# A graph network kernel: edge counts from every 16th destination, parameters on ScalarE's DMA queue, the preparing operations interleaved, and x plus h added body by body on GpSimd

## The chip, the cores and the metric

The kernel runs on one NeuronCore of one Trainium2 chip. The metric is the device time of one execution in microseconds (us). Engines are named as in the profile: PE is TensorE, DVE is VectorE, ACT is ScalarE, POOL is GpSimd and SP is SyncE; SPq and ACTq are the instruction queues of SP and ACT, from which DMA transfers are issued.

## What is computed

There are 6250 nodes with 96 features (x), and 100000 edges (src, dst), sorted by dst. Four graph layers follow one another. Each takes h = relu(layernorm(x)) and adds its result to x:

```python
h = jnp.maximum(_layernorm(x, axis=-1), 0.0)
x = x + _L0_gnn_ref(h, qW, kW, vW, src, dst)   # attention over edges; returns h + res
h = jnp.maximum(_layernorm(x, axis=-1), 0.0)
x = x + _L1_gnn_ref(h, src, dst, W, b)         # softmax-weighted messages
h = jnp.maximum(_layernorm(x, axis=-1), 0.0)
x = x + _L2_gnn_ref(h, edge_index)             # 10 steps of propagation
h = jnp.maximum(_layernorm(x, axis=-1), 0.0)
x = x + _L3_gnn_ref(h, edge_index, W1, b1, W2, b2)   # two graph convolutions
```

The change touches what precedes the attention of the first layer: loading, the first layer norm, and sorting the edges into buckets. The first layer returns h plus its sum, so that x becomes x + h + res; the kernel adds h to x early.

## The kernel before

The nodes lie as 49 tiles of 128 (TILES), the last one with 106. They are also 25 groups of 256 destination nodes (GROUPS). Seven tiles make a body; there are seven bodies (BODIES). X and H are 128 x 49 x 96 arrays of float32 in SBUF. The kernel is written in Bass: each engine's instructions stand in program order, and semaphores (`then_inc`, `wait_ge`) order the engines among each other. The code of a stage is given as one function for each engine.

`constants_and_loads` (line 137) makes constants on POOL, and issues all loads from SP: the destinations of all edges (`dall`, 125 x 800 integers, line 160), 48 tiles of X (line 161), the last tile of X (line 164, after a memset of that tile), three weights of the attention (line 167) and three weights and biases of later layers (lines 169 and 170).

`load_edges` (line 175) finds, for every group, the first edge whose destination is in it. Since dst is sorted, this is the number of edges with dst below 256 g. DVE counts for 13 of the 25 groups (line 202: compare all 800 columns, sum them) and ACT for 12 (line 234: a sign, summed). PE sums over the partitions (line 222), and DVE turns the sums into integers (lines 207 and 209), kept below 100000 - CAP, where CAP = 4608 is the number of edges that are loaded for a group; a group has 4000 on average. Then the edges of each group are loaded (line 226) from an address read from that result: the sources from SP, 25 loads, and the destinations from ACT, four after each turn of the layer norm.

The layer norm (class `Norm`, line 257) runs in the same function, body by body, in turns. In turn t, DVE scales body t-2 (lines 293 and 295), makes the variance of body t-1 (lines 281 and 283) and centers body t (lines 267, 269 and 271). ACT takes the root for body t-1 (line 288), squares body t (line 276), and issues its loads. DVE's first turn waits for both parts of X (line 210). At the end all engines wait for all edge loads and for the norm.

`bucket_edges` (line 586) comes next. It begins with `projection.units()` (line 493): from the squares of the attention's weights (line 496), their column sums on PE (line 498) and a root on ACT (line 505), powers of two are made that scale the weights, all on DVE in between (lines 500 to 523). The same function issues on POOL the addition of H to the whole of X (line 524) and a small memset (line 525). Then `vector()` prepares the edges (lines 643 to 661): the destination relative to the group, whether it is valid, the tile and the place in the tile of the source. It waits for a small iota `base` of POOL (line 739). After that comes the bucket loop with 25 groups (line 663), in which DVE compares, PE counts and places, and ACT copies results. Its first instruction is `bt` (line 697).

The bucket loop is followed by the attention (from about 345 us on), the message layer and the dense products with adjacency matrices that are streamed from HBM.

`general_layers` is the other branch of a test on the data, and isn't taken with these inputs; the change adapts a wait in it.

## Time and profile before

| | |
|---|---|
| median of 3 runs | 4294.57 us (4292.96 to 4298.17) |
| profiled execution, its own time | 4297.05 us |
| its span | 4295.7 us, 126142 instructions |
| busy | PE 3995.0 us (93%), DVE 1965.0 (46%), ACT 1457.2 (34%), POOL 598.2 (14%) |

The page's picture of the whole span, in 40 slices of 107 us, one digit for each (busy tenths; 9 is 90% or more):

```profile
PE   2668999999997999899999999999999999979898
...
DVE  8997999999998232322222222222222222251211
ACT  2226777777777000122222222222222222220100
POOL 1003656566662000000000000000000000000000
PEclk9778999999998999999999999999999999989999
DMA  1004554555554333265655656565666666546574
```

PEclk is the clock that TensorE was granted, in tenths of full speed. The stages are told apart by who is busy: the first three slices are loading, norm, preparation and the bucket loop; the next nine or so the attention, and from the fourteenth on the products with the adjacency matrices. In a row in order of time, the first number is the start in us from the start of the span, the second the time from the start of the first to the end of the last instruction of the row, `out<-in` names the buffers, then come the shapes (partitions x elements in a partition), `x4` is the number of merged instructions, and brackets tell how long the engine had been idle and what ended that.

### The profile page before, as it was taken

The page shows a single profiled execution, that of the slowest core. Times are in us where ns is not written, and L with a number is a line of the kernel's source. Part 1 is how long each engine was busy: PE and PEld are TensorE (multiplying, and loading weights), DVE is VectorE, ACT ScalarE, POOL GpSimd, SP SyncE. Part 2 cuts the span into 40 slices and gives each one's busy share as a digit, 9 for nine tenths or more (in the row PEclk, how much of TensorE's full clock was granted, in tenths as well). Part 3 has the DMA queues.
Part 4 walks back from the last instruction along what each step waited for, and adds up shares of the span by engine and source line. Part 5 has one row for each costly group of instructions (what it writes and reads, how often), then busy time and mean ns, then how long its engine had stood idle before and what let it go on. Part 6 is the DMA issues. An engine that isn't in the chain of part 4 may idle for free.

```text
span 4295.7 us, 126142 instructions
## 1 busy us (share of the span) xinstructions
PE 3995.0 (93%) x46462; PEld 3759.2 (88%) x46462; DVE 1965.0 (46%) x4522; ACT 1457.2 (34%) x4612; POOL 598.2 (14%) x701
## 2 busy tenths in 40 slices
PE   2668999999997999899999999999999999979898
PEld 1557999999995556699999999999999999979898
DVE  8997999999998232322222222222222222251211
ACT  2226777777777000122222222222222222220100
POOL 1003656566662000000000000000000000000000
PEclk9778999999998999999999999999999999989999
DMA  1004554555554333265655656565666666546574
GB/s 37 2 2 123 168 168 153 173 163 157 172 158 153 112 107 109 94 205 201 205 200 204 202 202 205 200 205 200 205 202 202 205 200 205 200 152 204 165 214 138
DMA packets 304057, 705.71 MB, mean 164 GB/s; under 512 B 32572, under 2 KB 228540, under 8 KB 303929
## 3 DMA queue, kind: packets, MB, share of 16 engines
q1 hardware_dynamic: 300328, 703.43, 50.6%
q8 instruction: 94, 1.54, 0.1%
q10 hardware_dynamic: 3600, 0.46, 0.1%
q14 instruction: 35, 0.28, 0.0%
HBM read 620.51 MB, written 83.32 MB: 164 GB/s over the span
## 4 chain that ended last, share of the span: by engine, by line
PE 71%; DVE 11%; issue 6%; POOL 4%; DMA 4%; ACT 1%; SPq 1%; ACTq 1%; DVEq 0%; POOLq 0%
PE sum L1539 46%; PE sum L1284 14%; PE sum3a L1284 4%; DMA rows<-slot_rows_d 3%; POOL sc L1006 2%; PE pk L1054 2%; DVE onerank L734 1%; POOL wv L1011 1%; PE pr L1076 1%; DVE qk L930 1%; DVE sc L937 1%; PE pq L1066 1%; DVE hT L949 1%; DVE hd L978 1%; DVE bt L697 1%
## 5 line engine op out<-in xcount | busy, mean ns | idle before, releaser
L1539 PE MATMUL sum<-y,ring 128*128 128x192 f16 x12005 | 994.7, 247 | 4.3 <-ACT y L1441 4.3
L1539 PEld LDWEIGHTS sum<-y,ring 128*128 128x128 fp8e4 x12005 | 993.4, 98 | 5.0 <-issue 4.5
L1539 PE MATMUL sum<-u2b,ring 128*128 128x192 f16 x12005 | 991.2, 246 | 0.0
L1539 PEld LDWEIGHTS sum<-u2b,ring 128*128 128x128 fp8e4 x12005 | 990.5, 98 | 0.0
L1284 PE MATMUL sum<-u,ring 128*128 128x385 f16 (+1 forms) x4802 | 614.1, 288 | 31.4 <-ACT u L1409 22.2
L1547 DVE TENSOR_TENSOR z<-lo,sum 128x96 f32<-128x96 f32 x490 | 124.7, 254 | 1120.0 <-ACT lo L1562 1119.5
L1284 PEld LDWEIGHTS sum<-u,ring 128*128 128x128 fp8e4 x4802 | 435.8, 98 | 200.1 <-issue 38.3
L1054 PE MATMUL pk<-kv,hT 128*128 128x192 f16 x4900 | 488.4, 247 | 22.5 <-DVE hT L949 15.4
L1054 PEld LDWEIGHTS pk<-kv,hT 128*128 128x128 f16 x4900 | 409.0, 99 | 32.0 <-DVE hT L949 15.1
L1139 ACT ACTIVATE kvs<-pk 128x384 f32<-128x384 f32 x735 | 309.1, 436 | 205.4 <-PE pk L1054 140.2
L1562 ACT ACTIVATE lo<-sum 128x96 f32<-128x96 f32 x490 | 122.6, 250 | 747.8 <-PE sum L1539 747.8
L1006 POOL TENSOR_SCALAR sc<-sc,bound 128x20 f32<-128x20 f32 x245 | 262.6, 1072 | 454.9 <-DVE sc L937 454.7
L1076 PE MATMUL pr<-wv,hs 128*128 128x101 f32 x2450 | 323.9, 280 | 1.4 <-POOL wv L1011 1.4
L1076 PEld LDWEIGHTS pr<-wv,hs 128*128 128x128 f32 x2450 | 293.4, 192 | 9.9 <-ACT sums L1146 8.2
L1011 POOL TENSOR_TENSOR wv<-kvs,wv 128x480 f32<-128x480 f32 x245 | 255.5, 1043 | 216.8 <-ACT wv L1125 216.8
L1284 PE MATMUL sum3a<-u,ring 128*128 128x192 f16 x2401 | 212.0, 250 | 30.3 <-ACT u L1682 28.2
L1284 PEld LDWEIGHTS sum3a<-u,ring 128*128 128x128 fp8e4 x2401 | 203.7, 99 | 35.7 <-issue 23.6
L973 DVE TENSOR_TENSOR hs<-count,ss 128x640 f32<-128x640 bf16 x245 | 199.3, 814 | 0.0
L1550 DVE SCALAR_TENSOR_TENSOR uf<-z,col_g,H 128x96 f32<-128x96 f32 x490 | 156.0, 318 | 90.0 <-DVE z L1547 90.0
L1118 ACT ACTIVATE col<-pt 128x512 uint16<-128x512 f32 (+1 forms) x343 | 178.7, 552 | 26.4 <-PE pt L1092 21.5
L1108 ACT ACTIVATE row<-pc 128x512 uint16<-128x512 f32 (+1 forms) x343 | 185.2, 547 | 0.0
L949 DVE TENSOR_SCALAR hT<-rows,pid 128x640 f16<-128x640 f16 x490 | 180.8, 409 | 0.0
(251 smaller groups left out, 3709.7 us busy)
## 6 DMA issues: line engine op xcount, KB each, us to landing
ring<-adjacency_t SPq DMA_DIRECT2D x490, 800.0 KB, 4.3
ring<-adjacency SPq DMA_DIRECT2D x147, 896.0 KB, 5.0
rows<-slot_rows_d SPq DMA_DIRECT2D x245, 320.0 KB, 6.3
adjacency<-row SPq DMA_DIRECT2D x49, 800.0 KB, 3.4
adjacency_t<-col SPq DMA_DIRECT2D x49, 800.0 KB, 6.0
out_dram<-X SPq DMA_DIRECT2D x6, 336.0 KB
slot_rows_d<-slot_rows SPq DMA_DIRECT2D x4, 156.2 KB
es<-in_src_dram SPq DMA_DIRECT2D x25, 18.0 KB, 1.6
```

What stands on the lines that cost most here:

```text
L949: t = v.tensor_scalar(hT[i][:, 1 + m, :], rows[h][:, 1, :], k.pid[:, m:m + 1], None, ALU.is_equal)
L973: v.tensor_tensor(hs[h][:], under(k.count1[:], CHUNK), over(ss[b][:, 0, c, 0:CHUNK], P), ALU.is_equal).then_inc(k.hot.sem, 1)
L1006: pool.tensor_scalar(sc[i][:], sc[i][:], k.bound[:, 0:1], k.bound[:, 1:2], ALU.min, ALU.max).then_inc(k.clipped.sem, 1)
L1011: pool.tensor_tensor(wv[i][:, :, 0:D].rearrange("p g (h d) -> p g h d", d=DH), kv[i][:, :, D:2 * D].rearrange("p g (h d) -> p g h d", d=DH ...
L1054: t = pe.matmul(pk[(3 * e + n) % 2][:, place:place + 2 * D], hT[i][:, 1 + m, g * P:(g + 1) * P], k.kv[:, 2 * (g0 + g) + m, part, :], start ...
L1076: t = pe.matmul(pr[:, 0:AV], hs[e % HOMES][:, g, :], wv[i][:, g, :], start=g0 + g == 0, stop=g0 + g == GROUPS - 1)
L1108: a.activation(flat(row[b][:, g:g + count, :]), pc[u % 2][:, 0:count * P], ACT.Copy, accum_out=rowsum[:, bass.ds(X * (2 * UP) + u, 1)]).th ...
L1118: a.activation(flat(col[b][:, g:g + count, :]), pt[u % 2][:, 0:count * P], ACT.Copy).then_inc(k.out_t.sem, 1)
L1139: a.activation(flat(kv[i][:, 2 * n:2 * n + count, :]), pk[(3 * e + n) % 2][:, 0:count * 2 * D], ACT.Copy).then_inc(k.kv_out.sem, 1)
L1284: t = pe.matmul(self.ps[j][:, 0:self.cols], w[:, q, (j + odd) // 2, :, (j + odd) % 2], self.U[:, r * RING + q, 0:self.cols], start=r == q ...
L1539: m = pe.matmul(ps[r][:, 0:2 * D], w[:, t // 2, :, t % 2], U[:, t, 0:2 * D], start=t == 0, stop=t == TILES - 1)
L1550: v.scalar_tensor_tensor(uf[j][:], z[j][:], k.g[:, tile], flat(k.H[:, tile, :]), ALU.mult, ALU.add).then_inc(k.uf.sem, 1)
```

## The change

Seven edits, all ahead of the bucket loop:

- The counts look at every 16th destination (STRIDE), 50 of 800 columns, in one comparison against all 25 bounds and one reduction, both on DVE. The counts are multiplied by 16, and 16 is taken off, so that the loaded window begins at most 16 edges early. ACT counts nothing any more, and POOL's bounds lose an operation.
- The last tile of X and the nine parameter loads are issued from ACT instead of SP.
- ACT issues four destination loads ahead of the norm's first turn (`early`), and three in each turn (`a_turn`).
- POOL adds H to X body by body, each as soon as DVE has scaled it, in `load_edges`; the single addition in `units` is gone.
- `units` is split in three: `squares`, `roots` and `units`.
- They are put between the preparing operations of `vector()` in `bucket_edges`, whose order also changes.
- The memset of `tile0` goes from DVE to POOL, behind the iota `base`; `rel` waits for both.

```diff
@@ -25,6 +25,7 @@
 CAP = P * RUN
 SCAN = 125
 COLS = EDGES // SCAN
+STRIDE = 16
 CHUNK = 5
 CHUNKS = GROUPS // CHUNK
 CP = 2 * CHUNKS
@@ -160,19 +161,22 @@
         sp.dma_start(k.dall[:], dst_in.rearrange("(p e) -> p e", p=SCAN)).then_inc(k.dall_in.sem, 16)
         sp.dma_start(k.X[:, 0:TILES - 1, :],
                      x_in[0:NODES - LAST, :].rearrange("(k p) f -> p k f", p=P)).then_inc(k.x_in.sem, 16)
-        sp.wait_ge(k.x_zero.sem, k.x_zero.at(1))
-        sp.dma_start(k.X[0:LAST, TILES - 1, :], x_in[NODES - LAST:NODES, :]).then_inc(k.x_in.sem, 16)
+
+    def scalar():
+        a.wait_ge(k.x_zero.sem, k.x_zero.at(1))
+        a.dma_start(k.X[0:LAST, TILES - 1, :], x_in[NODES - LAST:NODES, :]).then_inc(k.x_in.sem, 16)
         qw, kw, vw, w1, b1, w31, b31, w32, b32 = ws
         for i, w in enumerate((qw, kw, vw)):
-            sp.dma_start(k.wq[:, i * D:(i + 1) * D], w).then_inc(k.params_in.sem, 16)
+            a.dma_start(k.wq[:, i * D:(i + 1) * D], w).then_inc(k.params_in.sem, 16)
         for b_, w, bias in zip(k.wl, (w1, w31, w32), (b1, b31, b32)):
-            sp.dma_start(b_[0:D, :], w).then_inc(k.params_in.sem, 16)
-            sp.dma_start(b_[D:D + 1, :], bias.rearrange("(a n) -> a n", a=1)).then_inc(k.params_in.sem, 16)
-
-    gpsimd(), vector(), sync()
+            a.dma_start(b_[0:D, :], w).then_inc(k.params_in.sem, 16)
+            a.dma_start(b_[D:D + 1, :], bias.rearrange("(a n) -> a n", a=1)).then_inc(k.params_in.sem, 16)
+
+    gpsimd(), vector(), scalar(), sync()
 
 
 def load_edges(k, src_in, dst_in):
+
 
 
 
@@ -180,33 +184,34 @@
     with ExitStack() as ctx:
         below = k.buf(ctx, "below", [SCAN, GROUPS], F32)
         bound = k.buf(ctx, "below_bound", [SCAN, GROUPS], F32)
-        junk = k.buf(ctx, "junk", [SCAN, COLS], BF16)
-        junk_a = k.buf(ctx, "junk_a", [SCAN, COLS], BF16)
+        less = k.buf(ctx, "less", [SCAN, GROUPS, COLS // STRIDE], BF16)
         first_f = k.buf(ctx, "first_fb", [1, GROUPS], F32)
         first = k.buf(ctx, "first", [1, GROUPS], I32)
         pc = k.bank(ctx, "pc")
-        half = GROUPS // 2 + 1
         norm = Norm(k)
+        early = 4
+        a_turn = 3
 
         def gpsimd():
-            pool.iota(bound[:], [[-GROUP, GROUPS]], base=0, channel_multiplier=0,
+            pool.iota(bound[:], [[GROUP, GROUPS]], base=0, channel_multiplier=0,
                       allow_small_or_imprecise_dtypes=True).then_inc(k.bound_in.sem, 1)
-            pool.wait_ge(k.bound_in.sem, k.bound_in.at(1))
-            pool.tensor_scalar(bound[:], bound[:], 0.5, None, ALU.add).then_inc(k.bound_in.sem, 1)
+            for b in range(BODIES):
+                pool.wait_ge(k.ln_h.sem, k.ln_h.at(b + 1))
+                t = tiles_of(b)
+                pool.tensor_tensor(k.X[:, t, :], k.X[:, t, :], k.H[:, t, :], ALU.add).then_inc(k.x_plus.sem, 1)
 
         def vector():
             v.wait_ge(k.dall_in.sem, k.dall_in.at(16))
-            for g in range(half):
-                if g:
-                    v.wait_ge(k.below.sem, k.below.at(g))
-                v.tensor_scalar(junk[:], k.dall[:], float(g * GROUP), None, ALU.is_lt, ALU.add,
-                                accum_out=below[:, g:g + 1]).then_inc(k.below.sem, 1)
-            v.wait_ge(k.below_a.sem, k.below_a.at(GROUPS - half))
-            v.tensor_scalar(below[:, half:], below[:, half:], -0.5, 0.5 * COLS, ALU.mult, ALU.add).then_inc(k.below.sem, 1)
+            v.wait_ge(k.bound_in.sem, k.bound_in.at(1))
+            some = k.dall[:].rearrange("p (e s) -> p e s", s=STRIDE)[:, :, 0]
+            v.tensor_tensor(less[:], under(some, GROUPS), over(bound[:], COLS // STRIDE), ALU.is_lt).then_inc(k.below.sem, 1)
+            v.wait_ge(k.below.sem, k.below.at(1))
+            v.tensor_reduce(below[:], less[:], AX.X, ALU.add).then_inc(k.below.sem, 1)
             v.wait_ge(k.first_ps.sem, k.first_ps.at(1))
-            v.tensor_scalar(first_f[:], pc[0:1, 0:GROUPS], float(EDGES - CAP), None, ALU.min).then_inc(k.first.sem, 1)
+            v.tensor_scalar(first_f[:], pc[0:1, 0:GROUPS], float(STRIDE), float(EDGES - CAP + STRIDE), ALU.mult,
+                            ALU.min).then_inc(k.first.sem, 1)
             v.wait_ge(k.first.sem, k.first.at(1))
-            v.tensor_copy(first[:], first_f[:]).then_inc(k.first.sem, 1)
+            v.tensor_scalar(first[:], first_f[:], -float(STRIDE), 0.0, ALU.add, ALU.max).then_inc(k.first.sem, 1)
             v.wait_ge(k.x_in.sem, k.x_in.at(32))
             for turn in range(BODIES + 2):
                 if turn >= 2:
@@ -218,7 +223,7 @@
 
         def tensor():
             pe.wait_ge(k.consts.sem, k.consts.at(1))
-            pe.wait_ge(k.below.sem, k.below.at(half + 1))
+            pe.wait_ge(k.below.sem, k.below.at(2))
             pe.matmul(pc[0:1, 0:GROUPS], k.ones[0:SCAN, 0:1], below[:], start=True, stop=True).then_inc(k.first_ps.sem, 1)
 
         def load(eng, g, buf_, arr):
@@ -226,20 +231,15 @@
             eng.dma_start(buf_[:, g, :], arr[bass.ds(at, CAP)].rearrange("(p r) -> p r", p=P)).then_inc(k.edges_in.sem, 16)
 
         def scalar():
-            a.wait_ge(k.dall_in.sem, k.dall_in.at(16))
-            a.wait_ge(k.bound_in.sem, k.bound_in.at(2))
-            for g in range(half, GROUPS):
-                if g > half:
-                    a.wait_ge(k.below_a.sem, k.below_a.at(g - half))
-                a.activation(junk_a[:], k.dall[:], ACT.Sign, bias=bound[:, g:g + 1],
-                             accum_out=below[:, g:g + 1]).then_inc(k.below_a.sem, 1)
             a.wait_ge(k.first.sem, k.first.at(2))
+            for g in range(early):
+                load(a, g, k.ed, dst_in)
             for turn in range(BODIES + 1):
                 if turn >= 1:
                     norm.deviation(turn - 1)
                 if turn < BODIES:
                     norm.square(turn)
-                for g in range(4 * turn, min(4 * turn + 4, GROUPS)):
+                for g in range(early + a_turn * turn, min(early + a_turn * (turn + 1), GROUPS)):
                     load(a, g, k.ed, dst_in)
 
         def sync():
@@ -490,12 +490,14 @@
         self.turned = k.bank(ctx, "q_turned")
         self.out = ctx.enter_context(k.nc.psum_tensor("q_out", [P, self.PAIR, 512], F32))
 
-    def units(self):
-        k, v, a, pe, pool = self.k, self.k.v, self.k.a, self.k.pe, self.k.pool
-        unit, per_unit = self.unit, self.per_unit
+    def squares(self):
+        k, v, pe = self.k, self.k.v, self.k.pe
         v.tensor_tensor(self.w2[:], k.wq[:], k.wq[:], ALU.mult).then_inc(k.q_unit.sem, 1)
         pe.wait_ge(k.q_unit.sem, k.q_unit.at(1))
         pe.matmul(self.turned[:, 0:3 * D], k.ones[0:D, :], self.w2[:], start=True, stop=True).then_inc(k.q_unit_ps.sem, 1)
+
+    def roots(self):
+        k, v, a, unit = self.k, self.k.v, self.k.a, self.unit
         v.wait_ge(k.q_unit_ps.sem, k.q_unit_ps.at(1))
         v.tensor_reduce(unit[:], self.turned[:, 0:3 * D].rearrange("p (w d) -> p w d", w=3), AX.X,
                         ALU.max).then_inc(k.q_unit.sem, 1)
@@ -503,6 +505,10 @@
         v.tensor_scalar(unit[:], unit[:], 1.01 * D, 1e-30, ALU.mult, ALU.max).then_inc(k.q_unit.sem, 1)
         a.wait_ge(k.q_unit.sem, k.q_unit.at(3))
         a.sqrt(unit[:], unit[:]).then_inc(k.q_root.sem, 1)
+
+    def units(self):
+        k, v, a, pe, pool = self.k, self.k.v, self.k.a, self.k.pe, self.k.pool
+        unit, per_unit = self.unit, self.per_unit
         v.wait_ge(k.q_root.sem, k.q_root.at(1))
         v.tensor_scalar(unit[:].bitcast(I32), unit[:].bitcast(I32), EXPONENT, None, ALU.bitwise_and).then_inc(k.q_unit.sem, 1)
         v.wait_ge(k.q_unit.sem, k.q_unit.at(4))
@@ -521,10 +527,9 @@
         v.tensor_scalar(k.bound[:, 1:2], k.bound[:, 0:1], -CLIP, None, ALU.mult).then_inc(k.q_per.sem, 1)
         v.wait_ge(k.q_per.sem, k.q_per.at(4))
         v.tensor_scalar(k.bound[:, 0:1], k.bound[:, 0:1], CLIP, None, ALU.mult).then_inc(k.q_per.sem, 1)
-        pool.tensor_tensor(k.X[:], k.X[:], k.H[:], ALU.add).then_inc(k.x_plus.sem, 1)
         pool.memset(k.kv[:, TILES:BTILES, :, :], 0.0).then_inc(k.kv_zero.sem, 1)
         pe.wait_ge(k.q_scaled.sem, k.q_scaled.at(1))
-        a.wait_ge(k.x_plus.sem, k.x_plus.at(1))
+        a.wait_ge(k.x_plus.sem, k.x_plus.at(BODIES))
 
     def tiles(self, g):
         return range(self.PAIR * g, min(self.PAIR * (g + 1), TILES))
@@ -637,29 +642,28 @@
             row = t[:, g, 0:RUN]
             return bass.AP(row.tensor, row.offset, [row.ap[0], [2, TWOS_RUN], [1, RUN]])
 
-        projection.units()
-
         def vector():
-            v.memset(tile0[:], 0.0).then_inc(k.prepared.sem, 1)
+            projection.squares()
             v.tensor_scalar(count0_2[:], over(k.count1[:], 2), 1.0, None, ALU.subtract)
             v.tensor_copy(number_2[:], over(k.count1[:, 0:TILES], 2))
-            v.wait_ge(k.base1.sem, k.base1.at(1))
+            v.wait_ge(k.base1.sem, k.base1.at(2))
             v.tensor_tensor(rel[:], k.ed[:], over(base[:], RUN), ALU.subtract).then_inc(k.prepared.sem, 1)
-            v.wait_ge(k.prepared.sem, k.prepared.at(2))
+            v.tensor_scalar(ti[:], k.es[:], 7, None, ALU.logical_shift_right).then_inc(k.prepared.sem, 1)
+            projection.roots()
+            v.wait_ge(k.prepared.sem, k.prepared.at(1))
             v.tensor_scalar(valid[:], rel[:], float(GROUP - 1), None, ALU.is_le).then_inc(k.prepared.sem, 1)
+            v.tensor_scalar(dloc[:], rel[:], 1.0, None, ALU.add)
             v.wait_ge(k.prepared.sem, k.prepared.at(3))
             v.scalar_tensor_tensor(valid[:], rel[:], 0.0, valid[:], ALU.is_ge, ALU.mult).then_inc(k.prepared.sem, 1)
-            v.tensor_scalar(dloc[:], rel[:], 1.0, None, ALU.add)
+            projection.units()
+            v.wait_ge(k.prepared.sem, k.prepared.at(4))
+            v.scalar_tensor_tensor(tile1, ti[:], 1.0, valid[:], ALU.add, ALU.mult).then_inc(k.prepared.sem, 1)
+            v.wait_ge(k.prepared.sem, k.prepared.at(5))
             v.tensor_scalar(ti[:], k.es[:], P - 1, None, ALU.bitwise_and).then_inc(k.prepared.sem, 1)
-            v.wait_ge(k.prepared.sem, k.prepared.at(5))
+            v.tensor_copy(tile_odd[:, :, 0:2 * RUN - 1], tile0[:, :, 1:2 * RUN]).then_inc(k.prepared.sem, 1)
+            v.wait_ge(k.prepared.sem, k.prepared.at(6))
             v.tensor_scalar(sloc[:], ti[:], 1.0, None, ALU.add).then_inc(k.prepared.sem, 1)
-            v.wait_ge(k.prepared.sem, k.prepared.at(6))
-            v.tensor_scalar(ti[:], k.es[:], 7, None, ALU.logical_shift_right).then_inc(k.prepared.sem, 1)
-            v.wait_ge(k.prepared.sem, k.prepared.at(7))
-            v.scalar_tensor_tensor(tile1, ti[:], 1.0, valid[:], ALU.add, ALU.mult).then_inc(k.prepared.sem, 1)
             v.wait_ge(k.prepared.sem, k.prepared.at(8))
-            v.tensor_copy(tile_odd[:, :, 0:2 * RUN - 1], tile0[:, :, 1:2 * RUN]).then_inc(k.prepared.sem, 1)
-            v.wait_ge(k.prepared.sem, k.prepared.at(9))
             for turn in range(GROUPS + 1):
                 if turn:
                     vector_before(turn - 1)
@@ -738,6 +742,7 @@
         def gpsimd():
             pool.iota(base[:], [[GROUP, GROUPS]], base=0, channel_multiplier=0,
                       allow_small_or_imprecise_dtypes=True).then_inc(k.base1.sem, 1)
+            pool.memset(tile0[:], 0.0).then_inc(k.base1.sem, 1)
 
         def tensor():
             for turn in range(GROUPS + 1):
@@ -1955,7 +1960,7 @@
     v.wait_ge(k.ln_h.sem, k.ln_h.at(0))
     v.tensor_tensor(k.X[:], k.X[:], k.H[:], ALU.add).then_inc(k.x_plus.sem, 1)
     for e in (v, a, k.pe):
-        e.wait_ge(k.x_plus.sem, k.x_plus.at(2))
+        e.wait_ge(k.x_plus.sem, k.x_plus.at(BODIES + 1))
     with ExitStack() as ctx:
         qkv = k.buf(ctx, "e_allb", [P, TILES, 3 * D], F32)
         linear(k, "e_qkv_lin", k.H, k.wq, 3 * D, False, a, lambda t, ps: a.activation(qkv[:, t, :], ps, ACT.Copy))
```

## Rows read from the trace of the kernel before

**Rows 1.** Stretches of the span: length, busy time per engine, PEclk, DMA share, GB/s

```profile
53.60:74.60 21.00, 1.30 (x2) 0.50 (x2) 18.68 (x27) 0.20 (x1) 10.87 (x3) 1.00 0.00 0
74.60:325.00 250.40, 167.28 (x2518) 144.06 (x2519) 245.36 (x379) 54.15 (x152) 0.00 (x0) 0.79 0.01 1
```

**Rows 2.** Start of the span in order of time: start, length, engine, line, shapes

```profile
1.44 0.86 SPq L161 DMA_DIRECT2D X<-in_x_dram  x1
...
2.36 8.86 SPq L164 DMA_DIRECT2D X<-in_x_dram  x1
...
11.26 1.03 SPq L167 DMA_DIRECT2D wq<-in_L_gnn_qW_dram  x1
...
15.11 0.28 SPq L170 DMA_DIRECT2D wl<-in_L_gnn_b_dram  x1
```

**Rows 3.** Two early stretches, for the traffic in the last two columns

```profile
0.00:12.00 12.00, 0.00 (x0) 0.00 (x0) 6.88 (x14) 6.20 (x10) 1.82 (x12) 1.00 0.77 216
...
13.00:16.00 3.00, 0.00 (x0) 0.00 (x0) 2.90 (x7) 2.90 (x7) 0.00 (x0) 1.00 0.40 104
```

**Rows 4.** Edge counts and first turn of the layer norm, in order of time

```profile
6.95 0.98 DVE L202 TENSOR_SCALAR_CACHE_REDUCE junk<-dall 125x800 bf16<-125x800 int32 x1 [3.69 <-DMA dall<-in_dst_dram]
...
21.11 0.83 DVE L267 TENSOR_REDUCE col<-X 128x7 f32<-128x672 f32 x1
...
22.21 26.36 SPq L226 DMA_DIRECT2D es<-in_src_dram  x25
23.13 0.76 ACT L276 ACTIVATE T<-H 128x672 f32<-128x672 f32 x1 [3.17 <-DVE H L271]
...
24.07 3.50 ACTq L226 DMA_DIRECT2D ed<-in_dst_dram  x4
```

**Rows 5.** Later turns of the layer norm, in order of time

```profile
27.60 1.28 ACT L288 ACT_TABLE_LOAD   x1 [3.71 <-issue]
...
32.97 0.19 DVE L293 RECIPROCAL col<-col 128x7 f32<-128x7 f32 x1
...
33.20 0.86 DVE L295 SCALAR_TENSOR_TENSOR H<-H,col 128x672 f32<-128x672 f32 x1
...
34.86 0.17 DVE L283 TENSOR_SCALAR col<-col 128x7 f32<-128x7 f32 x1
...
36.02 0.86 DVE L271 TENSOR_TENSOR H<-X,col 128x672 f32<-128x672 f32 x1
...
50.01 0.20 DVE L293 RECIPROCAL col<-col 128x7 f32<-128x7 f32 x1 [0.27 <-ACT col L288]
...
50.75 0.34 ACTq L226 DMA_DIRECT2D ed<-in_dst_dram  x1
```

**Rows 6.** One moment at which both queues issue, in order of time

```profile
28.66 0.33 SPq L226 DMA_DIRECT2D es<-in_src_dram  x1
28.67 0.36 ACTq L226 DMA_DIRECT2D ed<-in_dst_dram  x1
```

**Rows 7.** Between the layer norm and the bucket loop, in order of time

```profile
53.59 10.40 POOL L524 TENSOR_TENSOR X<-X,H 128x4704 f32<-128x4704 f32 x1 [50.88 <-DVE H L295]
...
55.54 0.46 DVE L500 TENSOR_REDUCE q_unitb<-q_turned 128x3 f32<-128x288 f32 x1 [1.48 <-PE q_turned L498]
56.03 8.34 DVE L503 TENSOR_SCALAR q_unitb<-q_unitb 128x3 f32<-128x3 f32 x1
63.94 0.41 POOL L525 MEMSET kv<- 128x384 f16 x1
...
66.46 0.81 DVE L643 MEMSET tile<- 128x900 uint32 x1
...
67.49 1.08 DVE L647 TENSOR_TENSOR rel<-ed,base 128x900 f32<-128x900 int32 x1
...
74.63 1.08 DVE L697 TENSOR_TENSOR bt<-number,tile 128x1764 bf16<-128x1764 bf16 x1
```

**Rows 8.** POOL's clip in the attention: length of one in ns, least, median, most

```profile
L1006 POOL TENSOR_SCALAR sc<-sc,bound x245: 347/1175/1420, 350.0 to 1330.9; 128x20 f32<-128x20 f32 x123
```

More of the change, by code:

```diff
@@ L124, in signals @@
         k.sig(x) for x in ("x_plus", "q_unit", "q_unit_ps", "q_root", "q_scaled", "q_per", "q_hi", "q_lo"))
-    k.bound_in, k.below_a = k.sig("bound_in"), k.sig("below_a")
+    k.bound_in = k.sig("bound_in")
     k.rows_t, k.rows_sb, k.rows_out, k.kv_zero = (k.sig(x) for x in ("rows_t", "rows_sb", "rows_out", "kv_zero"))
@@ L137, in constants_and_loads @@
 def constants_and_loads(k, x_in, dst_in, ws):
-    v, pool, sp = k.v, k.pool, k.sp
+    v, a, pool, sp = k.v, k.a, k.pool, k.sp
     def gpsimd():
```

## The prediction

> **What bounds the kernel now.** I read the page's busy slices first: PE fills almost everything after the first fortieths, and DVE fills those. So I cut the span into stretches [rows 1]. Between 74.6 and 325 us DVE is busy for 245.4 of 250.4 us: the bucket loop is a DVE loop, and what comes after it hangs on its end. The change touches only what lies before that loop. Its worth is therefore how much earlier the loop's first operation (the comparison `bt`, line 697, at 74.63 us) can start, provided that the 4221 us behind it stay as they are.
>
> Before the loop the trace in order of time shows four pieces. The loads: SP issues X at 1.44 us and then sits 8.86 us in the next issue, a small one, before the nine parameter loads go out between 11.26 and 15.39 [rows 2]. The edge counts, from 6.95 to 21.1 us on DVE and ACT together [rows 4]. The layer norm, 21.11 to 53.6 us, in seven turns. And the preparation, 53.6 to 74.6 us, of which DVE spends 8.34 us in a multiplication of three columns while POOL adds H to X for 10.40 us [rows 7]. Its own engine is not slow there: it is held by POOL and ends just 0.02 us after POOL's next operation, a memset, does.
>
> **Part 1, edge counts: no longer on the path.** Removed are 13 passes of DVE (0.98 us each and a read-out, to 20.4) and the 12 of ACT beside them [rows 4]. Added are one comparison of 25 x 50 = 1250 columns and one reduction of as many. The nearest rows are `rel` (900 columns of int32 against a broadcast, 1.08 us [rows 7]) and the norm's reduction (672 columns, 0.83 us [rows 4]); at their rates both take some 1.5 us. The 64-byte step of the new operand is in no row; twice the time would add 1.5. With the matmul and two small operations (0.8 us), the starts are known at 6.95 + 3.8 = 10.7 us instead of 21.1.
>
> But X is not there yet. By 12 us 2.59 MB had moved, and the counts' input, X and X's last tile make 2.8 MB; 0.31 MB more moved from 13 to 16 us, the parameters and the rear of X [rows 3]. X landed between 13 and 16 us; from the tail of traffic I take 15. In the new kernel the parameters travel beside X and not behind it (0.22 MB, 0.7 us at the 0.3 MB per us of the busy stretch), and the first edge loads too. I take 16.5 us for the start of the first centering, with 13 and 18 as ends. That hides the whole count, a doubled comparison included. Of the 14 us that the counts occupied, 21.1 - 16.5 = 4.6 are left as gain.
>
> SP's 25 source loads take 26.4 us [rows 4]; from 11.7 they end at 38, before the norm does: cost nothing.
>
> **Part 2, the norm's turns.** ACT issued four destination loads in each turn. Before: a turn of 17.04 / 4 = 4.26 us from 32.97 to 50.01; DVE's own work in it, from the reciprocal at 32.97 to the end of the next centering at 36.88, is 3.9, with overlap 3.8 [rows 5]. So ACT's issues set the pace. One load costs 1.03 us (four in 3.50 [rows 4]). With four issued before the norm, hidden under the wait for X (10.7 + 0.6 to about 14.8, then a table load of 1.28 [rows 5], still before the first square at 16.5 + 2.0), and three in a turn, the first root comes 1.0 us sooner and DVE sets the pace: 3.8 a turn.
>
> Against this, x plus h is now added on POOL inside the norm. A slice costs 10.40 / 7 = 1.49 us [rows 7], starts 0.14 us after DVE's scaling (the gap in the same place, 53.45 to 53.59), and ends 1.63 after it. The small multiplication of the variance comes 0.80 us after that scaling ends (34.06 to 34.86 [rows 5]), and is of the same kind as the one held for 8.34 us. That one took up work about 0.15 us before POOL's last operation was over (ended 64.37, own time 0.17, POOL 64.35). So each of six slices costs DVE 1.63 - 0.15 - 0.80 = 0.68 us. Bounds: nothing (small operation let through), and 1.5 (POOL itself starting late, as below). A turn is then 3.82 + 0.68 = 4.5: worse than the 4.26 of now. From the start of the first centering: reciprocal 0 at +7.0, reciprocal 5 at +7.0 + 5 x 4.5 = 29.5, the last body and its scaling 4.8 more, in all 34.3 against 32.5 before (21.11 to 53.6). The last destination load is issued near +32.4 and lands some 1.7 later: it ties with the norm, where it had slack. **The norm ends at 16.5 + 34.3 = 50.8 instead of 53.6, a gain of 2.8 us** (4.6 less 1.8).
>
> **Part 3, the preparation.** POOL still has a seventh slice (to +1.6), the memset of kv (0.4), a base iota (0.1) and now the memset of tile0, 1800 two-byte columns. At the kv memset's 0.41 us for 384 columns [rows 7] it is 1.6 to 1.9; counted in words, 0.9. DVE's new wait for that memset ends at +3.7; behind it on DVE stands everything else of the preparation, and only the squares and two small copies go before. Here the 8.34 us stall is turned into a wait of about 3.
>
> From there DVE does what it did: 7.1 us from `rel` at 67.49 to `bt`, less about 0.5 of dependency gaps that the interleaving fills; the three columns' bit operations and scalings 1.7 (64.4 to 66.46, less the round trip of the root to ACT, now hidden); the reduction 0.46 and its multiplication 0.2 [rows 7]. That is 9.0. The memset of 0.81 has left DVE. So 3.7 + 9.0 = 12.7 us in place of 74.63 - 53.6 = 21.0: **a gain of 8.3 us**, with 7.5 and 9.5 as ends.
>
> **Sum.** 2.8 + 8.3 = 11.1 us: the loop starts at 63.5. The profiled execution took 4297.05 us, so it would be 4286.0; it lay 2.5 us above the median of the three runs, 4294.57, and against this I predict **4283.5 us** (-0.26%). About 0.2%, 8.6 us, is what a measurement of this kernel can tell from no change; the forecast is not far beyond it.
>
> **One place where the trace leaves a choice.** What did SP's 8.86 us wait for? ACT now issues ten loads just behind X. At one moment of the trace both queues issue together and take 0.33 and 0.36 us [rows 6], as when alone: the queues don't shut each other out over small loads. Nothing in the trace shows ACT issuing behind a large load of SP, though. I sum with free ACT issues (done by 6 us), and price the other case as a rival.
>
> The Trainium skill (Perfetto Trace Analysis, DMA Instruction — HWDGE) has one descriptor generator shared by the issuing sequencers and locked until a transfer's descriptors are made. By it ACT would stand behind X as SP did; by rows 6 it does not, though those transfers are too small to refute it.
>
> **Rivals.**
> *ACT's issues stand behind X.* ACT is then free at 15.4 us, where SP was [rows 2]. Its four early loads end at 15.4 + 0.6 + 3.5 = 19.5, the table load at 20.8, and the first square waits for that instead of coming at 18.5. Everything behind moves by 2.3: gain 8.8, 4285.8 us. For it: 8.86 us for a 40 KB load. Against: rows 6.
>
> *POOL's slices cost DVE nothing.* If a multiplication of seven columns is let through, 6 x 0.68 = 4.1 us more are gained: 15.2 in all, 4279.4 us. Against it stands the one of three columns that was held.
>
> *POOL's slices cost twice as much.* POOL's clip of 20 columns takes 0.35 us at least but 1.18 in the median [rows 8]: POOL also waits for DVE. With 0.8 more a turn, 4.9 are lost: gain 6.2, 4288.4 us, not to be told from no change.
>
> *Slower.* The same place, another size: if a slice gets its turn only after DVE's next wide operations and then holds DVE for its whole length, a turn loses s us. The gain is gone at 6 x (s - 0.68) = 11.1, s = 2.5; at s = 4.2 the kernel takes 4304.6 us. Rows 8 shows no such hold above 1.42 us.
>
> *The gain does not reach the end.* The loop starts sooner, but the clock or a transfer behind it takes it back: 4294.6 us. The loop's DVE share of 98% speaks against it inside the loop; of the 4000 us after it I know only that nothing there refers to absolute time.
>
> **How the numbers follow.** Chances: forecast 0.47, ACT behind X 0.25, no cost of slices 0.10, doubled cost 0.08, slower 0.05, gain lost 0.05. The forecast's own ends come from X's landing (+3.5, -1.5), the slices, tile0's memset (about 0.8 either way) and a median's scatter of some 2 us: 4279 to 4288. The range 4279.0 to 4289.0 also takes in three rivals and leaves out the last two and the outer parts of the others. Faster by over 0.2% means below 4286.0: 0.87 of the forecast (0.41), half of ACT behind X (0.13) and all of the third case (0.10), about 0.65. Slower by over 0.2%: 0.05. The rest, 0.30, is within.
>
> **What would show it.** Right: the counts end near 11 us; the first centering starts at 16 to 17; ACT's ten issues end by 7 us; the variance's small multiplications last 0.8 to 0.9 us where POOL runs and 0.17 where not; turns of 4.5 us; `rel` waits for POOL's tile0 memset; `bt` first starts near 63.5, and everything later is shifted by the same 11 us. Wrong: an ACT issue of several us at the start; turns of 3.8 or above 5; a first `bt` before 60 or after 68; or a shift at the loop that isn't found at the end.

## The result and the profile after

The changed kernel takes 4280.5 us (median of 7 runs, 4278.66 to 4284.03) against 4295.8 (7 runs) of the kernel before. The ratio is 0.9967, with a 95% interval of 0.9955 to 0.9978: 15.3 us by the medians, 9.5 to 19 by the interval. The changed kernel, run again later as a control, gave 0.9965 (0.9951 to 0.9978). The forecast was 4283.5 us, from 4279.0 to 4289.0.

The profiled execution has a span of 4282.7 us, 13.0 less than before. Cut at the same places as [rows 1], the preparation and the bucket loop read as follows (columns as there: stretch, length, busy time of PE, weight loads, DVE, ACT and POOL, clock, DMA share, GB/s):

```profile
49.60:61.96 12.36, 1.30 (x2) 0.50 (x2) 10.58 (x27) 0.21 (x1) 3.68 (x4) 1.00 0.00 1
61.96:312.00 250.04, 167.40 (x2514) 144.26 (x2515) 245.03 (x378) 53.81 (x151) 0.00 (x0) 0.78 0.01 2
```

The loop is the same 250 us with the same 245 us of DVE. What lies ahead of it is 12.7 us shorter. The following marks, each the start of an operation in both traces, show where that comes from and that it is kept:

| | before | after | sooner |
|---|---|---|---|
| first centering | 21.11 | 15.59 | 5.5 |
| POOL's first operation behind the norm (after: its seventh slice) | 53.59 | 49.66 | 3.9 |
| first comparison of the bucket loop | 74.63 | 61.96 | 12.7 |
| last one | 306.5 | 293.9 | 12.6 |
| first product of the attention | 343.5 | 331.0 | 12.5 |
| last one | 1328.0 | 1314.0 | 14.0 |
| last product with the adjacency matrices | 4278.4 | 4265.6 | 12.8 |

The first of these marks in order of time. ACT issues what SP issued in [rows 2]; the counts follow in two operations:

```profile
1.06 0.56 ACTq L167 DMA_DIRECT2D X<-in_x_dram  x1
...
3.36 1.36 ACTq L172 DMA_DIRECT2D wl<-in_L_gnn_W_dram  x1
...
6.16 0.32 ACTq L173 DMA_DIRECT2D wl<-in_L_gnn_b_dram  x1
7.00 2.24 DVE L207 TENSOR_TENSOR less<-dall,below_bound 125x1250 bf16<-125x1250 int32 x1 [3.74 <-DMA dall<-in_dst_dram]
9.27 1.46 DVE L209 TENSOR_REDUCE below<-less 125x25 f32<-125x1250 bf16 x1
```

ACT's ten issues run from 1.06 to 6.48 us while X is in flight. The longest takes 1.36 us, and none stands for 8.86 us as SP's did. The comparison took 2.24 us and the reduction 1.46. Then DVE waits:

```profile
11.36 0.17 DVE L214 TENSOR_SCALAR first<-first_fb 1x25 int32<-1x25 f32 x1
12.49 3.62 ACTq L231 DMA_DIRECT2D ed<-in_dst_dram  x4
12.57 26.39 SPq L231 DMA_DIRECT2D es<-in_src_dram  x25
15.59 0.85 DVE L267 TENSOR_REDUCE col<-X 128x7 f32<-128x672 f32 x1 [4.07 <-DMA X<-in_x_dram]
16.14 1.28 ACT L276 ACT_TABLE_LOAD   x1 [16.14 <-issue]
...
17.57 0.76 ACT L276 ACTIVATE T<-H 128x672 f32<-128x672 f32 x1
```

The starts are known at 11.5 us, but X lands at 15.6. In between ACT issues its four early loads and takes the table, which end at 17.42, so that the first square (17.57) comes no later than its input allows (17.54). A turn of the norm:

```profile
23.38 1.60 POOL L201 TENSOR_TENSOR X<-X,H 128x672 f32<-128x672 f32 x1 [21.05 <-DVE H L295]
24.09 0.91 DVE L283 TENSOR_SCALAR col<-col 128x7 f32<-128x7 f32 x1
...
26.78 0.20 DVE L293 RECIPROCAL col<-col 128x7 f32<-128x7 f32 x1
...
45.03 0.20 DVE L293 RECIPROCAL col<-col 128x7 f32<-128x7 f32 x1
...
49.66 1.60 POOL L201 TENSOR_TENSOR X<-X,H 128x672 f32<-128x672 f32 x1 [1.87 <-DVE H L295]
```

Here is the price of the body-by-body addition. The variance's multiplication (line 283) lasts 0.91 us beside POOL's slice, where it lasts 0.17 in [rows 5]. A turn, from one reciprocal to the next, takes (45.03 - 26.78) / 4 = 4.56 us over four of them, longer than before (4.26), and the first slice of POOL takes 1.60. The norm gives back 1.6 us of the 5.5 that the earlier start brought. The preparation, to be read against [rows 7]:

```profile
49.80 1.77 DVE L495 TENSOR_TENSOR wq_squares<-wq 96x288 f32<-96x288 f32 x1
...
51.67 1.67 POOL L745 MEMSET tile<- 128x1800 bf16 x1
...
53.38 1.09 DVE L650 TENSOR_TENSOR rel<-ed,base 128x900 f32<-128x900 int32 x1 [1.44 <-POOL tile L745]
...
61.96 1.08 DVE L701 TENSOR_TENSOR bt<-number,tile 128x1764 bf16<-128x1764 bf16 x1
```

The small multiplication that stood 8.34 us is not held now (line 505, 0.17 us). In its place the squares (line 495) take 1.77 us; in the kernel before they took 0.39, beside the start of POOL's addition:

```profile
53.67 0.39 DVE L496 TENSOR_TENSOR wq_squares<-wq 96x288 f32<-96x288 f32 x1
```

And `rel` waits 1.44 us for POOL's memset of tile0 (51.67 to 53.34).

### The profile page after: what moved, and what is told of

It reads as the page before. It is cut to its first block, busy times and chain, and to the rows that moved or that the text cites. A ratio compares the mean times of both kernels' runs of the same rounds, so it can differ in the third digit from the quotient of the medians.

```text
span 4282.7 us, 126097 instructions
## 1 busy us (share of the span) xinstructions
PE 3994.3 (93%) x46462; PEld 3761.0 (88%) x46462; DVE 1951.5 (46%) x4496; ACT 1446.9 (34%) x4588; POOL 601.5 (14%) x707
## 4 chain that ended last, share of the span: by engine, by line
PE 74%; DVE 11%; issue 6%; POOL 4%; DMA 2%; ACT 1%; DVEq 0%; SPq 0%; ACTq 0%; POOLq 0%
PE sum L1544 46%; PE sum L1289 14%; PE sum3a L1289 4%; PE pk L1059 3%; POOL sc L1011 2%; PE pr L1081 2%; POOL wv L1016 2%; DVE onerank L738 1%; DMA rows<-slot_rows_d 1%; DVE qk L935 1%; PE pq L1071 1%; DVE sc L942 1%; DVE hd L983 1%; DVE hT L954 1%; DVE bt L701 1%
```

## The experiments

The mark in all of them is the start of the first comparison of the bucket loop: 74.63 us before, 61.96 in the changed kernel, 62.18 in its control. The stretch behind that mark is identical code, and in 14 profiled kernels it took 4216.8 to 4222.3 us. A single run therefore says nothing at the end below some 3 us either way. The mark is finer, but it moves with the moment X lands: in the eight profiled kernels that issue the loads from ACT and change nothing that could delay the first centering, that centering started between 15.43 and 15.97 us. From the first centering to the mark it is 46.37 us in the changed kernel and 46.36 in its control, so this distance shows a tenth of a microsecond, and it is given below wherever it differs from what the mark says. All times below are of one profiled execution each unless a ratio is given.

**The loads on SP again**

```diff
-        a.dma_start(k.X[0:LAST, TILES - 1, :], x_in[NODES - LAST:NODES, :]).then_inc(k.x_in.sem, 16)
+        sp.dma_start(k.X[0:LAST, TILES - 1, :], x_in[NODES - LAST:NODES, :]).then_inc(k.x_in.sem, 16)
...
-            a.dma_start(k.wq[:, i * D:(i + 1) * D], w).then_inc(k.params_in.sem, 16)
+            sp.dma_start(k.wq[:, i * D:(i + 1) * D], w).then_inc(k.params_in.sem, 16)
```

> The changed kernel with the last tile of X and the nine parameter loads issued from SP again. Mark: the bucket loop's first comparison, at 61.96 us in the changed kernel and 74.63 before. Theory (the other queue only moves issues that nothing waits for): SP is held for 8 to 9 us behind X again, its source loads start 3 us later and still end before the norm; the first centering starts at 15.1 to 15.6 us, the mark stays within 0.5 us of 61.96. Rival (the queue matters, since X's last tile stands behind X and centering waits for it): centering after 16 us and the mark 1 us or more later.

In order of time, SP's issues around X and the first centering:

```profile
2.36 9.22 SPq L165 DMA_DIRECT2D X<-in_x_dram  x1
...
15.10 0.85 DVE L265 TENSOR_REDUCE col<-X 128x7 f32<-128x672 f32 x1 [3.02 <-DMA X<-in_x_dram]
...
16.78 26.33 SPq L229 DMA_DIRECT2D es<-in_src_dram  x25
```

SP stands 9.22 us again, X lands at 15.10 rather than 15.59, and the mark is at 61.48, half a microsecond sooner; from the first centering it is 46.38, as before. So all of the difference is X's landing, 0.3 to 0.9 us ahead of the eight others. What delays X there is not shown: with the loads on ACT the parameters travel beside X, but SP is also free to send source loads from 12.57 us on, which here start at 16.78. Those, 4.2 us later, still end at 43.1, before the norm. The other queue gained nothing. The changed kernel did show that ACT can issue past SP's X.

**The counts of before.** Lines 204 to 214 of the changed kernel were exchanged for the 13 passes of DVE and the 12 of ACT, with all else as changed:

```diff
-            v.tensor_tensor(less[:], under(some, GROUPS), over(bound[:], COLS // STRIDE), ALU.is_lt).then_inc(k.below.sem, 1)
-            v.wait_ge(k.below.sem, k.below.at(1))
-            v.tensor_reduce(below[:], less[:], AX.X, ALU.add).then_inc(k.below.sem, 1)
+            for g in range(half):
+                if g:
+                    v.wait_ge(k.below.sem, k.below.at(g))
+                v.tensor_scalar(junk[:], k.dall[:], float(g * GROUP), None, ALU.is_lt, ALU.add,
+                                accum_out=below[:, g:g + 1]).then_inc(k.below.sem, 1)
```

> The changed kernel with the counts of before (13 passes on DVE, 12 on ACT); all else as changed. Theory: centering can start at 21.1 us instead of 15.6, and in addition the first square waits for the four early loads, which can only be issued from 22 to 26 us, so the norm is 8.3 us later and the mark is at 70.3 us. Rival (the early loads cost nothing): only the 5.5 us of the start are lost, mark at 67.5 us.

```profile
21.57 0.83 DVE L279 TENSOR_REDUCE col<-X 128x7 f32<-128x672 f32 x1
...
26.58 0.76 ACT L288 ACTIVATE T<-H 128x672 f32<-128x672 f32 x1 [5.94 <-issue]
```

The mark is at 71.26 us: 9.3 lost, not 5.5, and 1.0 more than the theory said. The start is 6.0 us later rather than 5.5 (ACT's ten issues come first, so its table load stands at 6.33 and its counts begin at 7.63, where they began at 6.95 before). The rest, 3.3 us, lies behind the first centering: the first square starts 5.0 us after it, where 2.0 is enough, because the early loads stand in front of it until 26.54. `early` is only free because the counts are short.

**One addition behind the norm**

```diff
-            for b in range(BODIES):
-                pool.wait_ge(k.ln_h.sem, k.ln_h.at(b + 1))
-                t = tiles_of(b)
-                pool.tensor_tensor(k.X[:, t, :], k.X[:, t, :], k.H[:, t, :], ALU.add).then_inc(k.x_plus.sem, 1)
...
+        pool.tensor_tensor(k.X[:], k.X[:], k.H[:], ALU.add).then_inc(k.x_plus.sem, BODIES)
```

> The changed kernel with x plus h in one POOL operation behind the norm, as before, in the changed order of the preparation. Theory (a slice costs DVE 0.74 us in a turn, and POOL's work behind the norm is now waited for): turns of 3.8 us, the norm ends 4 us sooner at 45.5 to 46; the rel operation then waits for 10.4 + 0.4 + 0.3 + 1.7 us of POOL, and the mark is at 66 to 67.5 us. Rival (the new order of the preparation alone hides POOL's addition, slices add nothing): mark at 58 us.

In order of time (two reciprocals, one turn apart; then the preparation's head):

```profile
26.31 0.20 DVE L289 RECIPROCAL col<-col 128x7 f32<-128x7 f32 x1
...
30.14 0.20 DVE L289 RECIPROCAL col<-col 128x7 f32<-128x7 f32 x1
...
46.38 0.39 DVE L491 TENSOR_TENSOR wq_squares<-wq 96x288 f32<-96x288 f32 x1
46.41 10.30 POOL L526 TENSOR_TENSOR X<-X,H 128x4704 f32<-128x4704 f32 x1 [44.09 <-DMA ed<-in_dst_dram]
46.78 10.44 DVE L644 TENSOR_SCALAR count<-count 128x256 bf16<-128x256 bf16 x1
...
58.81 1.10 DVE L647 TENSOR_TENSOR rel<-ed,base 128x900 f32<-128x900 int32 x1 [1.44 <-POOL tile L742]
```

Without slices a turn takes 3.83 us, 0.73 less, and the norm ends at 46.2. POOL's 10.30 us come behind it instead: mark 67.40 us, 5.4 lost (5.2 from the first centering). The wait has two parts. The squares, starting 0.03 us ahead of POOL, take 0.39 us; the next operation, a small multiplication of `count` that takes 0.23 us in the kernel before, is held for 10.44. Then `rel` waits 1.44 us for POOL's memset of tile0, as in the changed kernel.

**Four loads a turn**

```diff
-        early = 4
-        a_turn = 3
+        early = 0
+        a_turn = 4
```

> The changed kernel with no early destination loads and four in each turn, as before. Theory (ACT's turn of 4.2 us lies under DVE's of 4.57 now): turns stay at 4.57 us, only the first root comes about 1 us later, mark at 62.8 to 63.2 us. Rival (ACT's issues still set the pace): turns longer than 4.57 us, mark beyond 64 us.

```profile
17.48 1.28 ACT L276 ACT_TABLE_LOAD   x1 [17.48 <-DVE H L271]
```

The turns were 4.57 us (reciprocals at 28.14 and 32.70), the first reciprocal came at 23.56 instead of 22.20, and the mark was at 62.95. So `early` and `a_turn` are worth 1.0 us (1.1 from the first centering), but not by the fourth load of the first turn. That load costs next to nothing, since one of the four goes out beside the table load, at 18.48: from the square to the root it is 4.54 us here and 4.39 in the changed kernel. What comes later is the square itself, at 18.78 instead of 17.57, since the table load now begins only when its input is there (17.48) and not ahead of it (16.14). With the slices in, three issues a turn instead of four gain nothing in the later turns.

**Only the slices, in the kernel before** (the third experiment's edit, the other way round):

```diff
+            for b in range(BODIES):
+                pool.wait_ge(k.ln_h.sem, k.ln_h.at(b + 1))
+                t = tiles_of(b)
+                pool.tensor_tensor(k.X[:, t, :], k.X[:, t, :], k.H[:, t, :], ALU.add).then_inc(k.x_plus.sem, 1)
...
-        pool.tensor_tensor(k.X[:], k.X[:], k.H[:], ALU.add).then_inc(k.x_plus.sem, 1)
```

> The kernel before with one edit of the change: POOL adds x and h body by body. Theory (the long hold of 8.3 us is taken away, a hold of 0.74 us a turn comes in, and ACT's pace of 4.2 us covers part of it): turns of 4.57 us, norm 2 us longer, the small multiplication behind the squares no longer held, the squares held for 1.4 us; mark at 70 to 71 us against 74.63. Rival (the holds only move): mark at 74 to 75 us.

```profile
56.56 1.77 DVE L500 TENSOR_TENSOR wq_squares<-wq 96x288 f32<-96x288 f32 x1
...
60.30 0.17 DVE L507 TENSOR_SCALAR q_unitb<-q_unitb 128x3 f32<-128x3 f32 x1
...
70.73 1.08 DVE L700 TENSOR_TENSOR bt<-number,tile 128x1764 bf16<-128x1764 bf16 x1
```

A turn went from 4.26 to 4.57 us (reciprocals at 33.88 and 52.18, four turns apart), the norm took 2.7 us longer, the squares stood 1.77 us, the small multiplication was free, and the mark went from 74.63 to 70.73: the slices alone gain 3.9 us (4.1 from the first centering).

**The scaling inside ACT's root**

```diff
+            pool.memset(eps[:], EPS_LN).then_inc(k.bound_in.sem, 1)
...
+        if self.eps is not None:
+            v.tensor_reduce(self.var[:, t], k.T[:, t, :], AX.X, ALU.add).then_inc(k.ln_vare.sem, 1)
+            return
...
+        if self.eps is not None:
+            a.activation(self.rstd[:, t], self.var[:, t], ACT.Sqrt, bias=self.eps[:, 0:1],
+                         scale=1.0 / D).then_inc(k.ln_std.sem, 1)
+            return
```

> The changed kernel with the variance's small multiplication taken from DVE and put into ACT's root (scale and bias of the same instruction), in this norm only. It is the operation that POOL's slices hold. Theory (the hold is over by the time of the next small DVE operation): turns of 3.7 us, norm 4 us shorter, mark at 57.5 to 58.5 us. Rival (the hold moves on to the mean's multiplication in the same turn): turns of 4.4 us and more, mark at 61 us or later.

```profile
26.09 0.19 DVE L303 RECIPROCAL col<-col 128x7 f32<-128x7 f32 x1
...
29.72 0.19 DVE L303 RECIPROCAL col<-col 128x7 f32<-128x7 f32 x1
...
57.63 1.08 DVE L712 TENSOR_TENSOR bt<-number,tile 128x1764 bf16<-128x1764 bf16 x1
```

With the held operation taken away, the turns are 3.63 us beside the same slices, and the mark is at 57.63: 4.3 us sooner (4.5 from the first centering). Of the 0.93 us that a turn loses, some 0.2 are the operation itself (3.83 without slices) and the rest is the hold. The hold did not move to the mean's multiplication.

**tile0's memset on DVE again**

```diff
+            v.memset(tile0[:], 0.0).then_inc(k.base1.sem, 1)
             v.wait_ge(k.base1.sem, k.base1.at(2))
...
-            pool.memset(tile0[:], 0.0).then_inc(k.base1.sem, 1)
```

> The changed kernel with the memset of tile0 on DVE again, ahead of the wait for base. DVE sat idle for 1.44 us there, waiting for POOL's memset of 1.67 us; its own takes 0.8. Theory: rel starts 0.6 us sooner, mark at 61.3 to 61.5 us. Rival (DVE's memset is held by POOL too): mark unchanged or later.

The operation `rel` started at 52.78 instead of 53.38, the mark was at 61.36. X landed 0.14 us sooner here, so moving that memset to POOL cost 0.5 us (45.91 from the first centering, against 46.37).

**X's first body in a load of its own**

```diff
-        sp.dma_start(k.X[:, 0:TILES - 1, :],
-                     x_in[0:NODES - LAST, :].rearrange("(k p) f -> p k f", p=P)).then_inc(k.x_in.sem, 16)
+        sp.dma_start(k.X[:, 0:RING, :],
+                     x_in[0:RING * P, :].rearrange("(k p) f -> p k f", p=P)).then_inc(k.x_first.sem, 16)
+        sp.dma_start(k.X[:, RING:TILES - 1, :],
+                     x_in[RING * P:NODES - LAST, :].rearrange("(k p) f -> p k f", p=P)).then_inc(k.x_in.sem, 16)
...
-            v.wait_ge(k.x_in.sem, k.x_in.at(32))
+            v.wait_ge(k.x_first.sem, k.x_first.at(16))
             for turn in range(BODIES + 2):
+                if turn == 1:
+                    v.wait_ge(k.x_in.sem, k.x_in.at(32))
```

> The changed kernel with X's first body in a load of its own ahead of the rest, and the first centering waiting for that alone. DVE idles 4.07 us there for X. Theory (the four early loads and the table load of ACT end at 17.4 us, and the first square stands behind them, so waiting for X costs hardly anything by itself): centering starts at 11.6 us, the first square stays at 17.4 us, mark within 0.4 us of 61.96. Rival (X's landing alone sets the start): mark 3.5 to 4 us sooner, at 58 us.

```profile
11.77 0.83 DVE L271 TENSOR_REDUCE col<-X 128x7 f32<-128x672 f32 x1
...
16.38 1.28 ACT L280 ACT_TABLE_LOAD   x1 [16.38 <-issue]
17.11 0.34 ACTq L235 DMA_DIRECT2D ed<-in_dst_dram  x1
17.67 0.76 ACT L280 ACTIVATE T<-H 128x672 f32<-128x672 f32 x1
...
19.52 1.28 ACT L292 ACT_TABLE_LOAD   x1 [1.09 <-issue]
```

Centering started at 11.77 us, 3.8 sooner, and the square still at 17.67, behind the loads and the table. The mark was at 61.10: 0.9 us gained, where the theory said at most 0.4. It comes from the first root. With the square's input there early, ACT's queue issues one of the turn's three loads during the table load, at 17.11, and the root's own table load follows at 19.52 instead of 20.66; in the changed kernel DVE idles 0.92 us for the first root, here not at all. The rival is out; the bound on my theory was too tight.

**Units in a row.** The calls of `squares`, `roots` and `units` stand together at the head of the preparation, all else as changed:

```diff
-            projection.squares()
+            projection.squares(), projection.roots(), projection.units()
...
-            projection.roots()
...
-            projection.units()
```

> The changed kernel with squares, roots and units one behind the other at the head of the preparation, as before the change; POOL's slices and all else as changed. Theory (the interleaving hides the round trips to PE and ACT, and lets the units run after the wait for POOL rather than ahead of it): rel starts at 55.5 to 56.5 instead of 53.38, the operations behind it take 2.3 us less, mark at 62 to 63 us, so the new order alone is worth 0 to 1 us. Rival (the order is what gained in the preparation): mark beyond 64 us.

The operation `rel` started at 55.80, and the mark was at 62.42, 46.99 from the first centering. Behind `rel` it is 6.6 us instead of 8.6. The interleaving is worth 0.6 us: while DVE waits for POOL's memset anyway, the units can as well be made there.

**Two edits together, and the units ahead of the norm.** The first kernel joins the folded scaling and the memset on DVE. The second adds to them that the units are made where DVE waits for X:

```diff
-        gpsimd(), vector(), tensor(), scalar(), sync()
+        gpsimd(), vector(), tensor()
+        v.wait_ge(k.params_in.sem, k.params_in.at(16 * 9))
+        projection.squares(), projection.roots(), projection.units()
+        normalise(), slices(), scalar(), sync()
```

> The changed kernel with two of those edits, the folded scaling and the tile0 memset on DVE. Theory (their gains lie one behind the other and add): mark at 57.0 to 57.3 us. Rival: the shorter norm ends before the last edge load lands, mark above 57.6.

The mark was at 57.38 us, with X landing 0.4 us later than in the changed kernel (15.97): the two gains add, 4.6 us together. It falls between the two bounds that I had put down, but counted from its own first centering (41.41 us, against 46.37 in the changed kernel) it is 5.0 sooner, the sum of 4.5 and 0.5.

> The changed kernel with the root's scale and bias folded in (as in the run before that did it), the tile0 memset on DVE, and the attention's scale units (squares, sums, root, scalings, kv memset) made while DVE waits for X, with the root's table load there too. Theory: 4.3 us from the folded scaling, 0.6 from the memset, about 1.3 from the table load that leaves the first turn, 2 from the units that leave the preparation; mark at 53 to 55 us against 61.96, time 7 to 9 us under the changed kernel's, 4272 to 4275 us. Rival (the edge loads become the bound, since ACT's 25 issues at 1.03 us and the norm's own work need some 35 us from 12.6): mark at 56 us or later.

> The changed kernel once more, as a control for the run beside it: mark at 61.5 to 62.4 us (it moves with the moment X lands, 15.4 to 15.9 in the runs so far), time 4278 to 4284 us.

```profile
13.79 0.46 DVE L513 TENSOR_TENSOR wq_squares<-wq 96x288 f32<-96x288 f32 x1 [2.23 <-DMA wl<-in_L_gnn_b_dram]
...
16.36 0.20 ACT L525 ACTIVATE q_unitb<-q_unitb 128x3 f32<-128x3 f32 x1 [8.64 <-DVE q_unitb L523]
...
17.36 3.52 ACTq L237 DMA_DIRECT2D ed<-in_dst_dram  x4
...
18.11 0.84 DVE L277 TENSOR_REDUCE col<-X 128x7 f32<-128x672 f32 x1
...
20.93 0.76 ACT L286 ACTIVATE T<-H 128x672 f32<-128x672 f32 x1 [4.36 <-DVE H L281]
...
47.62 1.61 DVE L665 TENSOR_SCALAR count<-count 128x256 bf16<-128x256 bf16 x1
```

This one beats both kernels: 4276.8 us (5 runs, 4276.71 to 4278.45), ratio to the kernel before 0.9955 (0.9942 to 0.9969), against 4281.7 and 0.9965 for the control on the same chip. Its mark is at 57.01 though, not at 53 to 55. The squares wait until 13.79 for the last parameter, and with the small operations behind them they keep DVE until the first centering starts at 18.11, 2.5 us later than in the changed kernel. The root on ACT stands ahead of the early loads, which are issued from 17.36 instead of 12.49 and end at 20.88; the square's input is ready at 20.05, so they cost 0.8 us more. In all the first square starts at 20.93, 3.4 us later than in the changed kernel, and that eats what the shorter preparation gains. Behind the norm the last slice finds no squares to hold, and holds the multiplication of `count` instead (1.61 us). Against the single run of the kernel of two edits (4276.8 us) the units ahead cannot be told from no gain. The rival's number (56 us or later) came true, but not its reason: the edge loads bound nothing but the first turn, and there by 0.8 us. That the units themselves push back the first centering, neither theory nor rival foresaw. Issuing the early loads ahead of the root was not tried; by these rows it would give back no more than those 0.8 us.

## Why the prediction was right

**Counts.** 3.0 us were expected for the two operations, 3.7 came: the comparison with the 64-byte step took 2.24, within its bound of 3. It was hidden, as said, since X landed 4.1 us after the starts were known.

**X's landing.** Taken at 16.5, it was 15.59, and 15.10 without the parameters beside it. They and SP's earlier source loads cost 0.5 us in that run, and not the 1.5 that I gave the parameters and the first edge loads; which of the two it was is not shown. This is the largest single miss, 0.9 us, well inside 13 to 18.

**ACT's issues.** The rival that they stand behind X (0.25) fell: ten issues in 5.4 us, the longest 1.36. The Trainium skill (Perfetto Trace Analysis, DMA Instruction — HWDGE) has one generator locked until a transfer's descriptors are made, and an issue's record lasting until they are. By that X's own issue, 0.86 us, had already set the generator free, so the prediction took from the page a wait that it doesn't give. SP's next issue behind X took 8.9 to 9.2 us all the same; ACT's, in the other kernel, did not. The wait goes with the queue that issued X. What it is for stays open.

**The slices.** Predicted: 1.49 us each on POOL and 0.68 lost in a turn of 4.5. Measured: 1.60, 0.74 and 4.56, and with one addition in place of the slices a turn was 3.83, so that they cost 0.73 to 0.74. The norm was to take 34.3 us from the first centering and took 34.07. The rivals of no cost and of twice the cost both fell, and with them the one that a slice is held off and then blocks for its whole length. The step to three issues a turn did not matter here: 4.2 us of ACT lie under 4.57 of DVE (the fourth experiment). The 1.0 us that I gave to an earlier first root did come: from the first square to the root it is 4.39 us, with three loads between them, and 5.77 with four in the kernel before.

**The preparation.** Predicted 3.7 + 9.0, measured 3.8 + 8.6, a gain of 8.7 us rather than 8.3. The 3.8 hold something that the sum didn't name: the squares stand 1.77 us beside the last slice. It cost nothing in the end, since `rel` waited for POOL's memset anyway.

**The sum** was 11.1 at the mark and came out at 12.7. Taken apart by experiment, the parts of the change are worth, each beside the others: the short counts 9.3 us, the slices 5.2 (4.1 in the kernel before), `early` and `a_turn` 1.1, the interleaving 0.6, tile0 on POOL -0.5 and the loads on ACT -0.5. They overlap, so they don't add to 12.7. What I had not priced by itself is that two of the six parts lose. The misses of the sum, 0.9 us for X, 0.2 for the norm and 0.4 for the preparation, all lie on the same side.

**The end.** The medians differ by 15.3 us, and by 14.1 for the control, the marks by 12.7, where 11.1 were forecast. That the time fell into the range says little by itself: the range would have held three of the rivals too (4285.8, 4279.4 and 4288.4 us), and it is the rows that tell them apart. The rival that the gain is lost on the way is out, 12.7 us at the loop being 12.8 at the last product with the adjacency matrices. The attention's stretch alone varies between 981 and 986 us among the kernels with the same code in it, and the interval holds 12.7. I don't claim more than that for the last 1.4 to 2.6 us.

## What to carry to other kernels

When a long operation of POOL holds a small one of DVE, cutting it up does not free DVE: each piece holds an operation of DVE that comes next and needs the same access, here 0.74 us a turn. Look for that operation, and give it to another engine; a scale and a bias ride along in ACT's activation at 0.1 us (0.30 against 0.21), and this was worth 4.3 us, a third of what the whole change gained. Then look again: behind the norm the hold went from the three-column multiplication to the squares, and with the squares gone to the multiplication of `count`. And before work is moved into an engine's idle time, ask what is queued behind it: the four early loads are free behind short counts and cost 3 us behind long ones; the units, put into DVE's wait for X, outlasted it by 2.5 us.

## What the runs showed of the hardware beyond what was expected

- The start decides who is held. The squares, a tensor_tensor with both inputs in SBUF, took 0.39 us when they started 0.03 us before POOL's addition (the third experiment) or 0.08 us after it (the kernel before, at 53.67, with the addition of [rows 7]), and 1.77 us when they started 0.13 to 0.14 us after it (the first and second experiments, the changed kernel). The Trainium skill (SBUF — State Buffer, SBUF: two separate sides) has DVE's operations in a two-port mode, and those with two SBUF inputs while POOL's operation reads SBUF, share an exclusive access with POOL, which whoever starts first keeps for the whole instruction. The runs agree, if POOL's recorded start lies about 0.1 us ahead of the moment at which it takes the access; the 0.08 us rest on one row.
- A comparison of 1250 columns that reads one operand in steps of 64 bytes takes 1.8 ns a column; `rel`, a subtraction without such a step, takes 1.2. No run changes the step alone.
- POOL's two-input addition takes 1.60 us for 672 columns and 10.3 to 10.4 for 4704: seven pieces cost 0.8 to 0.9 us more than one.
